# Column attention in 32-row tiles, with a channel-major product and projection

### What is the reference?

```python
q = prelu(bn(conv1x1(x, q_w)))            # 256 -> 32 channels; k and val likewise
qr = q.transpose(0, 3, 2, 1).reshape(B * W, H, 32)
kr = k.transpose(0, 3, 1, 2).reshape(B * W, 32, H)
att = softmax(qr @ kr, axis=-1)           # one 160x160 matrix for each column
for d in (1, 3, 5):
    t = relu(bn(dconv3x3(val, w_d, dilation=d)))
    branches.append(att @ t.transpose(0, 3, 1, 2).reshape(B * W, H, 32))
res = concatenate(branches, axis=0).reshape(B, W, H, 96)   # mixes branches and images
out = prelu(bn(conv1x1(res.transpose(0, 3, 2, 1), o_w)) + x)
```

### Which lines change?

Scores are made as 20 products of 32x32 weights on the diagonal of the array, straight from q and k in SBUF; GpSimd only multiplies q by a sign, in the rows stage. The exponentials sum their rows in the same instruction, GpSimd scales the probabilities by the reciprocal, and one VectorE instruction turns all 32x32 blocks of them. The product with t gives channels on partitions, as 20 products with 32 rows each, and ScalarE copies it to SBUF. The attended pixels lie channel-major in HBM and are read in pieces of 60 elements (120 in the tail) by a load for 5 strips (10 in the tail, counted in strips of 4 rows), already in the layout that the projection takes: 24 products with 32 rows each. The turn of pixels on TensorE, the regrouping of t by DMA and GpSimd's staging copies are gone. Stores move from ScalarE's queue to SyncE's, x and the output share one ring of buffers, and the tail's strips have 8 rows. The steps of columns are unrolled. In the rows stage only the layout of t, the sign and the place of some buffers differ.

```diff
-    att = nc.dram_tensor("attended", [ND * B * W, H, IC], F32, kind="Internal").ap()
+    att = nc.dram_tensor("attended", [IC, STREAM], F32, kind="Internal").ap()
...
+    def attended_rows(target, g, row, rows):
+        return bass.AP(tensor=att.tensor, offset=att.offset + target * (ND * PIX) + g * (ND * H) + row * ND,
+                       ap=[[STREAM, IC], [G * ND * H, WG], [1, ND * rows]])
...
-        t_img = sb("t_img", [128, WG, ND, H])
+        t_img = sb("t_img", [128, WG, NQ, ND, IC])
...
+        banks = ctx.enter_context(nc.psum_tensor("banks", [128, 8, 512], F32))
+        pv_ps = banks[:, 0:4, 0:H]
+        pr_ps = banks[:, 2:6, 0:KT * R * WG].rearrange("p g (f n) -> p g f n", f=KT)
+        s_ps = [banks[:, 6], banks[:, 7]]
+        qkv_ps = s_ps
+        conv_ps = [banks[:, 0], banks[:, 1]]
...
+            def store_attended(b, u):
+                sp.wait_ge(o_kept, b * (2 * NCH) + (2 * u + 4))
+                for d in range(ND):
+                    columns = bass.AP(
+                        tensor=att.tensor, offset=att.offset + b * PIX + d * (B * PIX) + u * H,
+                        ap=[[STREAM, IC], [WG * H, G], [1, H]])
+                    sp.dma_start(columns, obuf[IC * d:IC * d + IC, u % 2].rearrange("p (g h) -> p g h", g=G)).then_inc(att_out[u % 2], 16)
+            def load_attended(k, j):
+                sp.wait_ge(pr_done, k * NCH + (PER * max(j - 1, 0) + 1))
                 for g in range(G):
+                    sp.dma_start(abuf[IC * g:IC * g + IC, j % 2], attended_rows((3 * k) % B, g, AR * j, AR)).then_inc(a_in[j % 2], 16)
+            def load_residual(k, v):
+                sp.wait_ge(z_out[v % RX], k * (NCH // RX * 16) + (v // RX * 16 + 16))
+                sp.dma_start(xz[:, v % RX], x_rows[(3 * k) % B, :, :, v * (R * W):(v + 1) * (R * W)]).then_inc(xb_in[v % RX], 16)
+            def store_out(k, v):
+                sp.wait_ge(z_done, k * NCH + (v + 2))
+                sp.dma_start(out_rows[(3 * k) % B, :, :, v * (R * W):(v + 1) * (R * W)], xz[:, v % RX]).then_inc(z_out[v % RX], 16)
             def columns(b, k=None):
                 if k is not None:
+                    load_attended(k, 0)
+                for u in range(NCH):
+                    if k is not None:
+                        if u >= 3:
+                            store_out(k, u - 3)
+                        load_residual(k, u)
+                        if u % PER == 0 and u // PER + 1 < NA:
+                            load_attended(k, u // PER + 1)
+                    if u >= 2:
+                        store_attended(b, u - 2)
+                for u in (NCH - 2, NCH - 1):
+                    store_attended(b, u)
+                if k is not None:
+                    for v in range(NCH - 3, NCH):
+                        store_out(k, v)
...
+            def sign_q(b, s):
+                pool.wait_ge(qk_kept, b * (2 * NCH) + 2 * s + 2)
+                rows = q_img[:, :, bass.ds(s * R, R)]
+                pool.tensor_tensor(rows, rows, qsign[:, 0:1].unsqueeze(2).to_broadcast([128, WG, R]),
+                                   ALU.mult).then_inc(q_signed, 1)
+            def scale_prob(b, u):
+                m = u % 2
+                pool.wait_ge(den_done, b * NCH + (u + 1))
+                pool.tensor_tensor(prob[:, m], prob[:, m], rden[:, m].unsqueeze(2).to_broadcast([128, NQ, H]),
+                                   ALU.mult).then_inc(p_scaled, 1)
...
+            def scores(b, u):
                 for n, qs in enumerate((range(SQ), range(SQ, NQ))):
+                    pe.wait_ge(exp_done, b * (2 * NCH) + (2 * u + n + 1))
                     for a, q in enumerate(qs):
+                        for g in range(G):
+                            part = slice(IC * g, IC * g + IC)
+                            mm = pe.matmul(s_ps[n][part, H * a:H * a + H], q_img[part, u, IC * q:IC * q + IC],
+                                           k_img[part, u, :], start=True, stop=True)
                     mm.then_inc(s_done, 1)
+            def attend(b, u, k):
+                m = u % 2
+                pe.wait_ge(o_kept, b * (2 * NCH) + (2 * u + 2))
+                if k is not None:
+                    pe.wait_ge(z_added, k * (4 * NCH) + (4 * u + 2))
+                pe.wait_ge(pt_kept, b * NCH + (u + 3))
+                for n in range(NQ):
                     for g in range(G):
+                        part = slice(IC * g, IC * g + IC)
+                        mm = pe.matmul(pv_ps[0:NB, g], t_img[part, u, n].rearrange("c d h -> c (d h)"), probT[part, m, n, :],
+                                       start=(n == 0), stop=(n == NQ - 1))
                 mm.then_inc(pv_done, 1)
+            def project(b, k, v):
+                j, i = v // PER, v % PER
+                if i == 0:
+                    pe.wait_ge(a_in[j % 2], k * (NA // 2 * G * 16) + (j // 2 + 1) * (G * 16))
+                pe.wait_ge(z_added, k * (4 * NCH) + (4 * v + 4))
+                pe.wait_ge(o_kept, b * (2 * NCH) + (2 * v + 3))
                 for f in range(KT):
+                    for s in range(ND):
+                        for g in range(G):
+                            part = slice(IC * g, IC * g + IC)
+                            first = ND * R * i + s
+                            pixels = abuf[part, j % 2, :, first:first + ND * (R - 1) + 1:ND].rearrange("c w r -> c r w")
+                            mm = pe.matmul(pr_ps[:, g, f], wout[part, s, 128 * f:128 * f + 128], pixels,
+                                           start=(s == 0), stop=(s == ND - 1))
+                mm.then_inc(pr_done, 1)
...
+                for v in range(NT):
+                    j, i = v // TPER, v % TPER
+                    if i == 0:
+                        pe.wait_ge(last_a_in[j % 2], n * (NT // TPER // 2 * G * 16) + (j // 2 + 1) * (G * 16))
+                    for f in range(KT):
+                        pe.wait_ge(last_added, n * (KT * NT) + (KT * v + f + 1))
+                        for s in range(ND):
+                            for g in range(G):
+                                part = slice(IC * g, IC * g + IC)
+                                first = ND * TR * i + s
+                                pixels = tail_a[j % 2][part, :, first:first + ND * (TR - 1) + 1:ND].rearrange("c w r -> c r w")
+                                mm = pe.matmul(banks[:, 4 * f + g, 0:TR * WG], wout[part, s, 128 * f:128 * f + 128],
+                                               pixels, start=(s == 0), stop=(s == ND - 1))
+                        mm.then_inc(last_pr_done, 1)
...
+            def invert(b, u):
+                dve.wait_ge(exp_done, b * (2 * NCH) + (2 * u + 4))
+                dve.reciprocal(rden[:, u % 2], den[:, u % 2]).then_inc(den_done, 1)
+            def turn_prob(b, u):
+                m = u % 2
+                dve.wait_ge(pv_done, b * NCH + (u + 1))
+                dve.wait_ge(p_scaled, b * NCH + (u + 1))
+                dve.transpose(probT[:, m].rearrange("p n (q i) -> p n q i", i=IC),
+                              prob[:, m].rearrange("p q (i n) -> p n q i", n=NQ)).then_inc(pt_kept, 1)
+            def strip(xs, f, n):
+                return xs[:, f * n:(f + 1) * n].rearrange("p (i g) -> p g i", g=G)
+            def residual(k, v):
+                m = v % RX
+                dve.wait_ge(xb_in[m], k * (NCH // RX * 16) + (v // RX * 16 + 16))
+                dve.wait_ge(pr_done, k * NCH + (v + 2))
+                for gs in (slice(0, 2), slice(2, 4)):
+                    for f in range(KT):
+                        z = strip(xz[:, m].rearrange("p t n -> p (t n)"), f, R * W)[:, gs]
+                        dve.scalar_tensor_tensor(out=z, in0=pr_ps[:, gs, f], scalar=colbias[:, 3 + f:4 + f], in1=z,
+                                                 op0=ALU.add, op1=ALU.add).then_inc(z_added, 1)
+            def prelu_out(k, v):
+                dve.wait_ge(r_ready, k * NCH + (v + 1))
+                z = xz[:, v % RX].rearrange("p t n -> p (t n)")
                 dve.scalar_tensor_tensor(out=z, in0=rbuf[:, :], scalar=unleak[:, 3:4], in1=z,
                                          op0=ALU.mult, op1=ALU.add).then_inc(z_done, 1)
+            def columns(b):
+                row_max(b, 0)
+                for u in range(NCH):
+                    invert(b, u)
+                    if u + 1 < NCH:
+                        row_max(b, u + 1)
+                    turn_prob(b, u)
+            def columns_and_strips(b, k):
+                row_max(b, 0)
+                for u in range(NCH + 2):
+                    if 1 <= u <= NCH:
+                        turn_prob(b, u - 1)
+                    if u >= 2:
+                        residual(k, u - 2)
+                    if u < NCH:
+                        invert(b, u)
+                    if u + 1 < NCH:
+                        row_max(b, u + 1)
+                    if u >= 2:
+                        prelu_out(k, u - 2)
...
+            def exponentials(b, u):
```

(210 more changed lines are left out.)

443 lines of the change are left out of this document (88 added, 355 removed).

### Where does the old version spend its time?

One profiled execution on the slowest core, in us unless ns is written; L12 is line 12 of the kernel. 1 busy time (PEld: TensorE's weight loads), 2 busy tenths in 40 slices (PEclk: granted clock), 3 DMA queues, 4 the chain that ended last, 5 costly groups with the idle time before them and its releaser, 6 DMA issues.

```text
span 4830.1 us, 175705 instructions
## 1 busy us (share of the span) xinstructions
PE 3904.9 (81%) x64320; PEld 3238.1 (67%) x64320; DVE 2527.1 (52%) x5076; ACT 1853.5 (38%) x4165; POOL 892.4 (18%) x1619
## 2 busy tenths in 40 slices
PE   5788779777977888778887788777987778877887
PEld 4688669666966677667766677666776667755555
DVE  3256218423822577216762177622775227768778
ACT  2334224323423344224442244332443324434444
POOL 0044006202600332003320033100331013300000
PEclk9999999999999999999999999999999999989878
DMA  7944983695489787997779877798777978889999
GB/s 220 258 115 121 252 219 100 178 256 148 105 225 256 217 249 240 246 248 227 250 231 258 220 240 249 230 252 225 247 249 232 258 209 250 250 265 385 326 328 347
DMA packets 781392, 1132.84 MB, mean 235 GB/s; under 512 B 227200, under 2 KB 442848, under 8 KB 781280
## 3 DMA queue, kind: packets, MB, share of 16 engines
q1 hardware_dynamic: 525280, 814.85, 59.5%
q10 hardware_dynamic: 256000, 316.25, 19.8%
HBM read 749.99 MB, written 317.95 MB: 221 GB/s over the span
## 4 chain that ended last, share of the span: by engine, by line
DMA 31%; PE 25%; DVE 19%; issue 13%; ACT 6%; SPq 4%; DVEq 2%; ACTq 1%; POOL 0%; POOLq 0%
DMA v_padded<-vbuf 11%; DMA win<-v_padded 11%; DVE zbuf L685 6%; DVE probT L661 5%; ACT rbuf L837 5%; PE ps L462 5%; DMA xbuf<-x 4%; SPq L248 4%; PE pr_banks L437 3%; PE ps L485 3%; DMA out<-t_img 3%; PE ps L437 3%; PE ps L489 3%; PE ps L421 2%; PE pr_banks L570 2%
## 5 line engine op out<-in xcount | busy, mean ns | idle before, releaser
L823 ACT ACTIVATE prob<-ps,nmax 128x160 f32<-128x160 f32 x1600 | 531.6, 402 | 766.1 <-DVE nmax L653 766.1
L634 DVE SCALAR_TENSOR_TENSOR q_img<-ps,colbias,prob 128x160 f32 x320 | 159.8, 499 | 1071.4 <-ACT prob L770 1071.3
L512 PE MATMUL pr_banks<-win,wout 97*128 97x320 f32 x1600 | 552.8, 448 | 154.1 <-DVE zbuf L685 149.1
L437 PE MATMUL pr_banks<-win,wconv 128*32 128x160 f32 x11520 | 460.8, 315 | 224.8 <-DMA win<-v_padded 224.6
L770 ACT ACTIVATE prob<-ps,leakbias,alphas 128x160 f32<-128x160 f32 x960 | 395.6, 481 | 542.9 <-PE ps L425 540.8
L437 PE MATMUL ps<-win,wconv 128*32 128x160 f32 x11520 | 445.3, 307 | 184.4 <-DMA win<-v_padded 178.7
L437 PEld LDWEIGHTS pr_banks<-win,wconv 128*32 128x32 f32 x11520 | 394.3, 114 | 288.6 <-issue 265.5
L370 POOL COPY kcol<-k_img 128x128 f32 (+1 forms) x320 | 94.8, 296 | 2644.6 <-ACT t_img L783 2154.7
L421 PE MATMUL ps<-xbuf,wqkv 128*32 128x160 f32 x10240 | 432.9, 311 | 171.2 <-DMA xbuf<-x 113.2
L462 PE MATMUL ps<-kcol,qdiag 128*128 128x160 f32 x3200 | 523.4, 312 | 30.8 <-POOL qdiag L373 24.9
L437 PEld LDWEIGHTS ps<-win,wconv 128*32 128x32 f32 x11520 | 383.0, 111 | 243.3 <-issue 221.3
(11 more groups left out here) (75 smaller groups left out, 4824.1 us busy)
## 6 DMA issues: line engine op xcount, KB each, us to landing
xbuf<-x SPq DMA_DIRECT2D x520, 640.0 KB, 6.8
win<-v_padded SPq DMA_DIRECT2D x960, 255.0 KB, 4.8
out<-zbuf ACTq DMA_DIRECT2D x200, 640.0 KB, 4.5
attended<-obuf ACTq DMA_DIRECT2D x960, 80.0 KB
t_img<-x SPq DMA_DIRECT2D x120, 640.0 KB, 9.4
out<-t_img ACTq DMA_DIRECT2D x120, 640.0 KB, 7.6
tfirst<-tcol SPq DMA_DIRECT2D x1280, 48.0 KB
win<-attended SPq DMA_DIRECT2D x200, 240.0 KB, 4.3
```

The lines of the kernel that those rows point to most:

```text
L437: mm = pe.matmul(conv_ps[m][IC * g:IC * g + IC, d * PX:(d + 1) * PX], wconv[:, d, kw, :], window[:, m, d, :, WG * g + at:WG * g + at + WG] ...
L512: pe.matmul(pr_banks[:, PR_AT[n][f], 0:2 * W], wout[:, 128 * f:128 * f + 128], zc[:, m, 2 * W * n:2 * W * n + 2 * W], start=True, stop=Tru ...
L823: act.activation(prob[:, m, q], s_ps[n][:, H * a:H * a + H], ACT.Exp, bias=nmax[:, m, q:q + 1]).then_inc(exp_done, 1)
```

### What were the times without the change?

| what | value |
|---|---|
| time, median of 3 (lowest to highest) | 4835.69 us (4829.74 to 4846.99) |
| profiled execution: time / span | 4831.92 us / 4830.1 us |
| busy over the span: PE, PEld, DVE, ACT, POOL | 81%, 67%, 52%, 38%, 18% |
| mean granted TensorE clock | 0.956 |
| rows stage, for example 180 to 240 us | PE 46.02, DVE 13.23, ACT 18.08 us busy of 60; DMA share 0.97 |
| tail, for example 4740 to 4800 us | PE 48.69, DVE 50.44, ACT 28.58 us busy of 60; DMA share 1.04 |

### What happened to the run time?

Change in run time: +6.4%.

The changed kernel takes 5152.59 us in the median of 4 runs (5137.48 to 5157.91) beside 4841.34 us before: ratio 1.0639, 95% interval 1.0604 to 1.0674. The forecast was 4630 us; the kernel became slower.

What follows compares the result with a forecast made beforehand. TensorE was taken to bound steps of columns alone, a chain through TensorE, VectorE and ScalarE those with strips. The sum was 4836 - 45 - 160 = 4630 us, 8 times in 10 between 4440 and 4810.

Steps and rivals of the forecast that it cites:

- Row tiles run side by side: Scores, product with t and projection: row tiles were assumed to pack like the convolution's column tiles, 80 ns a product.
- the strongest way to a slower kernel: Product and projection: row tiles not side by side, 14.4 us a step, kernel about 6500 us; slower in all 0.14.
- Columns alone get faster, from 4.2 to between 3.6 and 3.9 us a step: Steps without strips: a chain of reciprocal, GpSimd's scaling, turn and handovers takes over from TensorE, 45 us saved.
- The projection costs 24 x 0.08 = 1.9 us a step: TensorE's projection in column steps: 24 products at the price of a convolution product with 32 columns, 80 ns.
- a chain through ScalarE's five exponentials: Steps with strips: scores, product, two copies, exponentials of 2.1 us and handovers, beside the projection, about 7.1 us.
- More and shorter DMA packets may eat 20 us: Column steps: 1024 shorter packets for 672, up to 1.3 us more a step; 20 us of the gain given up.
- the milder way to a slower kernel: Short packets slow steps and tail, kernel about 4900 us; slower in all had a chance of 0.14.
- With strips a step is about 7.1 us: Steps of columns with strips: down from 8.0 us, 0.9 us saved in each of 200 steps, 180 us.
- the 160 forecast: Stages with strips: the 180 us saved there, with 20 us of the gain given to DMA.
- The tail stays: Tail, full of transfers: left at no change, give or take 50 us.

### Why was the prediction wrong?

The kernel became 6.4% slower (1.0604 to 1.0674) where 4% faster was forecast. Two causes, each shown by taking it away, make all of the loss. With the projection reading adjacent elements the kernel took 4934 us instead of 5153; with the stores of attended columns issued by ScalarE instead of standing behind the pixel loads in SyncE's stream, 4957 us; with both, 4735 us, which is 2.2% faster than before (ratio 0.9785, 0.9725 to 0.9844). The gains are 219, 196 and 418 us, against a loss of about 311. The kernels with adjacent reads take other pixels than the output needs: they measure a cost and are no kernels to use.

- *Row tiles run side by side.* Right: a product with 32 rows and 96 columns of weights took 82 ns, a convolution's column tile 80 before. The fear that they don't, named as the strongest way to a slower kernel, did not come true.
- *Columns alone get faster, from 4.2 to between 3.6 and 3.9 us a step.* Right in direction: 3.5 us, and the three images without strips gained 85 us instead of the 45 of the forecast. That the step came out so near is partly luck: GpSimd's scaling took 1.5 us and not 2.0, the turn of the probabilities 1.6 us and not 1.0, and TensorE, busy for 55 of 60 us, was still close to being the bound.
- *The projection costs 24 x 0.08 = 1.9 us a step.* This term of the sum was mis-sized: it took 3.7 us. The path was wrong too: the forecast put the projection beside a chain through ScalarE's five exponentials, but in a step of the trace after, where the projection runs from 2402.3 to 2406.0 us, these end beside it at 2404.3; the projection lies on the chain from one of ScalarE's copies of attended columns to the next, in every one of 200 steps. The price of 80 ns came from products that read runs of 40 adjacent elements; the projection reads elements that lie 240 bytes apart. A record (each product leaves two) took 464 ns in the median so. In kernels that differ in these reads alone it took 379 ns with elements 12 bytes apart and 294 with adjacent ones (4 bytes), and with these the projection took the 1.9 us of the forecast. The Trainium skill, "SBUF — State Buffer", section "Door 1: The DMA port swizzle", says that SBUF has lines of 16 bytes and that an access to a new line pays a penalty. The trace agrees in the order of the three; at 12 bytes, where 3 of 4 reads meet a new line, half of the cost is there, (379 - 294)/(464 - 294). At 480 bytes, in the tail, 160 columns took 76 ns beside 79 ns at 240 bytes; by that rule every read meets a new line at both.
- *More and shorter DMA packets may eat 20 us.* The wrong question. The volume was priced, the order was not. The change put the loads of attended pixels and of x, the stores of attended columns and those of the output in one stream, which SyncE works off in order. A load of pixels waits there until the projection frees its buffer (30 times, 289.4 us in all), its four DMAs took 4.3 us to issue in one traced step, and the stores behind them come late; ScalarE's copy of attended columns then waited for its buffer 30 times, 205.6 us in all, and TensorE for the copy. With the stores on ScalarE's queue this wait is gone. With one long run for each partition in place of the short pieces 153.4 us of it stayed (the kernel took 5079 us), so short pieces, the milder way to a slower kernel in the forecast, are not the main cause. The Trainium skill, "DMA: Bandwidth & Descriptors", section "Issuing engines are not separate DMA queues", says that issuing DMAs from several engines saves only the time that the sequencer takes to initiate them, usually small beside the DMA itself. Here more was at stake, since the sequencer also waits for buffers: the stores' move to another queue saved 196 us.
- *With strips a step is about 7.1 us.* Even with adjacent reads and the stores on ScalarE's queue it took 7.5, because VectorE, whose sum the forecast made for the kernel before and not for the new one, is then busy for 57 of 60 us. The turn of 800 elements took 1.62 us, not the 1.0 assumed (the kernel before took 0.334 us for 160 elements, which makes 1.67), and four residual instructions of 0.78 replace two of 0.82. So the stages with strips (first to last projection there) gained 74 us of the 160 forecast. With the tail's 47 us more and the 32 us that the columns alone gained beyond the forecast, this is why 4735 us was reached and not 4630.
- *The tail stays.* It became 48 us longer. With long runs in its loads its projection took 534 us from first to last record instead of 567, so the short pieces make most of it; what makes the rest was not tried.

TensorE's lower clock in steps with strips (below) is no third cause of that size: in the changed kernel an undisturbed step took 8.58 us when its scores ran at the lower clock, and 8.45 us when they ran at full clock.

### What carries over to other kernels?

Price a matmul by a row that reads its moving operand in the same pattern: a new layout that saves turns on one engine can double the reads on another. When DMAs of different urgency move into one engine's stream, look for the one that waits for a buffer, since everything behind it waits too, two-buffered stores first. After removing a bound, add up every engine's step, also of the engine whose work only changed shape.

### What did the runs show of the hardware?

TensorE's clock fell in the stall, while TensorE waited for ScalarE's late copy. In the changed kernel, around that copy (windows of 2 us; busy PE, PEld, DVE, ACT, POOL, granted clock, DMA share, GB/s):

```profile
2420.00:2422.00 2.00, 0.00 (x0) 0.00 (x0) 2.00 (x2) 0.00 (x0) 0.00 (x0) 1.00 1.32 160
2422.00:2424.00 2.00, 0.00 (x0) 0.00 (x0) 0.18 (x1) 0.00 (x0) 0.00 (x0) 0.51 1.15 165
2424.00:2426.00 2.00, 0.00 (x0) 0.00 (x0) 0.00 (x0) 0.13 (x1) 0.00 (x0) 0.50 0.94 316
...
2430.00:2432.00 2.00, 2.00 (x32) 1.34 (x32) 1.66 (x3) 0.00 (x0) 0.00 (x0) 0.50 1.01 380
```

```profile
2430.21 2.55 PE L426 MATMUL banks<-k_img,q_img 32*32 32x160 f32 x40
```

TensorE had nothing to do from 2420 us on; the granted clock fell from 2.4 to 1.2 GHz and was still at 1.2 when TensorE worked again; the scores that began at 2430.21 us took 2.55 us, at full clock 1.56. It fell in steps without a stall too (0.74 between 2404 and 2406 us, in a projection, and 0.50 in the 2 us behind); why there was not tried. Between 2340 and 2400 us, in a strip stage, the granted clock was 0.86; with both causes taken away it was 0.94 to 1.00 in windows of 60 us within such stages. At half clock the scattered projection took hardly longer (3.83 us) than at full clock (3.73): its reads, not the array, set its pace. With adjacent reads the clock does count: the projection behind a stall, at 0.50 to 0.52 of full clock for most of its time, took 3.35 us, and 1.91 at full clock.

Second, the exponentials with a row sum leave a record of their own behind each, about 0.2 us. It overlaps the next exponential: two of them begin 0.37 us apart (2402.35 and 2402.72 us), where two without a row sum began 0.28 us apart before (803.11 and 803.39 us), so a row sum costs about 0.1 us:

```profile
L738 ACT ACTIVATION_READ_ACCUMULATOR prob<-banks,nmax x1600: 192/207/223, 284.8 to 4510.7; 128x1 f32 x178
```
